# A transformer kernel on one core: normalised row, residual and code joined into one row for the MoE scatter and loads

### Which function is being tuned?

```python
x = x + _attn(x, ln1_w, ln1_b, conv_w, attn_w, proj_w, 16)
x = x + _moe(x, ln2_w, ln2_b, router_w, expert_wv, expert_proj)
...
def _moe(x, ln_w, ln_b, router_w, expert_wv, expert_proj):
    h = _layernorm(x, ln_w, ln_b)
    expert_idx = jnp.argmax(h @ router_w, axis=-1)
    out = jnp.zeros_like(x)
    for e in range(E):                       # E = 4
        gate_raw, value = jnp.split(h @ expert_wv[e], 2, axis=-1)      # 128 -> 2 x 512
        y = gate_raw * jax.nn.sigmoid(gate_raw) * value @ expert_proj[e]
        out = out + jnp.where((expert_idx == e)[..., None], y, 0.0)
    return out
```

### What was edited?

The two sorted arrays become one with rows of 257 words: normalised row, residual, code. The normalised rows (Y, HN) and the residual (XRES) become parts of one tile XN, so that one indirect DMA scatters a token's whole row and one load brings a block. The block rows have eight buffers in place of four and four, and the loops over blocks of VectorE and TensorE get a period of eight. The bf16 parts of q and k (kq) that used the space of Y move to the space of Pt, for which ScalarE waits for the last stores before attention.

```diff
--- before.py
+++ after.py
@@ -44,6 +44,8 @@
 TROWS = SROWS + 2
 HP = H // 2
 LANES = 4
+ROW = 2 * C + 1
+ROWS = 8
 
 PARAMS = ["w_norm", "lambda_log", "mix_k", "mix_v", "mix_r", "decay", "first", "ln_w", "ln_b",
           "ln1_w", "ln1_b", "ln2_w", "ln2_b", "conv0", "conv1", "conv2"]
@@ -157,8 +159,8 @@
     qk_dram = nc.dram_tensor("qk_parts", [2, 3, P, TOK], BF16, kind="Internal").ap()
 
 
-    sorted_in, sorted_res = ([nc.dram_tensor(f"{name}{g}", [GB * P, w], F32, kind="Internal").ap()
-                              for g in range(GROUPS_G)] for name, w in (("sorted_in", C), ("sorted_res", C + 1)))
+    sorted_rows = [nc.dram_tensor(f"sorted_rows{g}", [GB * P, ROW], F32, kind="Internal").ap()
+                   for g in range(GROUPS_G)]
 
     with ExitStack() as ctx:
         def sb(name, shape, dt=F32):
@@ -173,10 +175,10 @@
 
         X = sb("X", [P, NT, C])
 
-        XR = sb("XR", [P, NT, C + 1])
-        XRES = XR[:, :, 0:C]
+        XN = sb("XN", [P, NT, ROW])
+        Y, XRES = XN[:, :, 0:C], XN[:, :, C:2 * C]
+        HN = Y
         codes = sb("codes", [P, NT])
-        Y = sb("Y", [P, NT, C])
         V = sb("V", [P, NT, C])
         XA = V
         bn = sb("bn", [P, NT, 6])
@@ -219,9 +221,6 @@
         rot = mix
         full, rem = rv, uu
 
-        kq = Y[:].rearrange("p n c -> p (n c)").bitcast(BF16)[:, 0:2 * 2 * 3 * CH].rearrange(
-            "p (u n a t) -> p u n a t", u=2, n=2, a=3)
-
         stack_q = sb("stack_q", [P, LANES * HP * T // 2])
         QS = stack_q[:].bitcast(BF16).rearrange("p (l h t) -> p l h t", l=LANES, h=HP)
         W_up = stack_q[:, 0:E * 2 * FF]
@@ -230,13 +229,15 @@
         KS = stack_k[:].bitcast(BF16).rearrange("p (l h t) -> p l h t", l=LANES, h=HP)
         Vx = sb("Vx", [P, 2, 2, H, 32])
         Pt = sb("Pt", [P, PTS, 2 * CH])
+
+        kq = Pt[:].rearrange("p g c -> p (g c)").bitcast(BF16)[:, 0:2 * 2 * 3 * CH].rearrange(
+            "p (u n a t) -> p u n a t", u=2, n=2, a=3)
         M = sb("M", [P, 2, 2, H])
 
         mp = hp[:].rearrange("p u s t -> p (u s t)").bitcast(BF16)[0:H, 0:LANES * 2 * T].rearrange(
             "h (l r t) -> h l r t", l=LANES, r=2)
         yr = xs[:].rearrange("p u t c -> p u (t c)")
         rden = sb("rden", [P, 2, 2, 2, 4])
-        HN = Y
 
         used = [0]
 
@@ -252,9 +253,9 @@
             return a.rearrange(f"p ({' '.join(names)}) -> p {' '.join(names)}",
                                **{k: v for k, v in zip(names, shape)})
 
-        hs = late(LANES, C)
+        rows = late(ROWS, ROW)
+        hs, res = rows[:, :, 0:C], rows[:, :, C:ROW]
         hT, yo = late(2, C), late(LANES, C)
-        res = late(LANES, C + 1)
         row = late(LANES).bitcast(U32)
         xTg, sg, glu, gT = ta, tr, gv, ga
         before = sb("before", [P, P])
@@ -334,9 +335,7 @@
         s_cnt = sem("s_cnt")
         route_v = sem("route_v")
         scattered = [sem(f"scattered{g}") for g in range(GROUPS_G)]
-        scattered_res = [sem(f"scattered_res{g}") for g in range(GROUPS_G)]
-        s_hs = Lanes([sem(f"s_hs{u}") for u in range(LANES)], 16)
-        s_lres = Lanes([sem(f"s_lres{u}") for u in range(LANES)], 16)
+        s_rows = Lanes([sem(f"s_rows{u}") for u in range(ROWS)], 16)
         outputs = [sem(f"outputs{u}") for u in range(LANES)]
         s_bT, s_hT, s_up, s_silu, s_glu, s_gT, s_gTc, s_dn, s_yc = (
             signal(k) for k in ("s_bT", "s_hT", "s_up", "s_silu", "s_glu", "s_gT", "s_gTc", "s_dn", "s_yc"))
@@ -370,7 +369,7 @@
 
         @block.sync
         def _(sp):
-            for s in (s_st, s_ldst, s_mrow, s_hs, s_lres):
+            for s in (s_st, s_ldst, s_mrow, s_rows):
                 s.start(sp)
             for c in range(NCH):
                 sp.dma_start(X[:, c * TPC:(c + 1) * TPC, :], x_tiles[:, c * TPC:(c + 1) * TPC, :])\
@@ -386,8 +385,10 @@
 
             sp.wait_ge(prep_pool, 3)
             for g in range(GROUPS_G):
-                for to, w in ((sorted_in, C), (sorted_res, C + 1)):
-                    sp.dma_start(to[g].rearrange("(p n) c -> p (n c)", p=P), stack_q[:, 0:GB * w]).then_inc(zeroed, 16)
+                for n0, n1 in ((0, GB // 2), (GB // 2, GB)):
+                    sp.dma_start(sorted_rows[g].rearrange("(p n) c -> p n c", p=P)[:, n0:n1, :],
+                                 stack_q[:, 0:(n1 - n0) * ROW].rearrange("p (n c) -> p n c", c=ROW))\
+                      .then_inc(zeroed, 16)
 
             def load_stack(b, u, turn):
 
@@ -437,23 +438,12 @@
             sp.dma_start(W_up, w_up).then_inc(ld_e, 16)
             sp.dma_start(W_down[:], w_down).then_inc(ld_e, 16)
 
-            def block_rows(tensors, k):
-                return tensors[k // GB][k % GB * P:(k % GB + 1) * P, :]
-
-
-            for s in range(NB + 2):
-                if s < NB:
-                    u = s % LANES
-                    if s % GB == 0:
-                        sp.wait_ge(scattered[s // GB], 16 * GT)
-                    sp.wait_ge(s_bT.sem, s_bT.done(s - LANES) if s >= LANES else 2)
-                    sp.dma_start(hs[:, u, :], block_rows(sorted_in, s)).then_inc(s_hs.sems[u], 16)
-                if s >= 2:
-                    k = s - 2
-                    if k % GB == 0:
-                        sp.wait_ge(scattered_res[k // GB], 16 * GT)
-                    sp.wait_ge(s_yc.sem, s_yc.done(k - LANES) if k >= LANES else 2)
-                    sp.dma_start(res[:, k % LANES, :], block_rows(sorted_res, k)).then_inc(s_lres.sems[k % LANES], 16)
+            for k in range(NB):
+                if k % GB == 0:
+                    sp.wait_ge(scattered[k // GB], 16 * GT)
+                sp.wait_ge(s_yc.sem, s_yc.done(k - ROWS) if k >= ROWS else 2)
+                sp.dma_start(rows[:, k % ROWS, :], sorted_rows[k // GB][k % GB * P:(k % GB + 1) * P, :])\
+                  .then_inc(s_rows.sems[k % ROWS], 16)
 
             for u in range(LANES):
                 sp.wait_ge(outputs[u], 16 * ((NB - u + LANES - 1) // LANES))
@@ -560,11 +550,11 @@
 
             run_steps(pool, B, attend, 2, loop=False)
 
-            def scatter(rows, to, g, t, done):
+            def scatter(g, t):
 
                 pool.indirect_dma_start(
-                    out=to[g], out_offset=bass.IndirectOffsetOnAxis(ap=pos[:, t:t + 1], axis=0),
-                    in_=rows[:, t, :], in_offset=None).then_inc(done[g], 16)
+                    out=sorted_rows[g], out_offset=bass.IndirectOffsetOnAxis(ap=pos[:, t:t + 1], axis=0),
+                    in_=XN[:, t, :], in_offset=None).then_inc(scattered[g], 16)
 
             def add_streams(c):
 
@@ -578,17 +568,14 @@
                 add_streams(c)
             pool.wait_ge(route_v, ROUTED[0])
             for t in range(GT):
-                scatter(HN, sorted_in, 0, t, scattered)
-            for t in range(GT):
-                scatter(XR, sorted_res, 0, t, scattered_res)
+                scatter(0, t)
             pool.wait_ge(route_v, ROUTED[1])
 
             for k in range(NB):
                 if k < GT:
                     if k % TPC == 0:
                         add_streams((GT + k) // TPC)
-                    scatter(HN, sorted_in, 1, GT + k, scattered)
-                    scatter(XR, sorted_res, 1, GT + k, scattered_res)
+                    scatter(1, GT + k)
 
                 pool.wait_ge(s_yc.sem, s_yc.done(k))
                 pool.indirect_dma_start(
@@ -616,7 +603,7 @@
             def constants(c, u, turn):
 
                 copies = [(masks_b[:, k, :], masks[:, 0, :]) for k in range(4)]
-                copies += [(before_b[:], before[:]), (ones_b[:], ones[:, 0:P]), (XR[:, :, C], codes[:])]
+                copies += [(before_b[:], before[:]), (ones_b[:], ones[:, 0:P]), (XN[:, :, 2 * C], codes[:])]
                 if c == 0:
                     act.wait_ge(ld_w2, 16 * N_W2)
                     act.wait_ge(prep_pool, 1)
@@ -742,6 +729,8 @@
                 if isinstance(b, int) and b == B - 1:
                     take_outputs(b, 1)
 
+            for u in range(2):
+                s_st.wait_done(act, u, NCH // 2 - 1)
             run_steps(act, B, attend, 2, peel=2)
             out_f = lambda c: s_out.freed(NEW0["F"] + c)
 
@@ -1099,15 +1088,16 @@
                     .then_inc(s_glu.sem, 1)
 
             def block_out(k, u, turn):
-                s_lres.wait_done(dve, u, turn)
+                s_rows.wait_done(dve, u, turn)
+                v = u % LANES
                 if not isinstance(k, int) or k >= LANES:
-                    dve.wait_ge(outputs[u], 16 * turn)
-                dve.tensor_scalar(row[:, u:u + 1], res[:, u, C:C + 1], -1.0, float(TOK), ALU.mult, ALU.add)
+                    dve.wait_ge(outputs[v], 16 * (turn * (ROWS // LANES) + u // LANES))
+                dve.tensor_scalar(row[:, v:v + 1], res[:, u, C:C + 1], -1.0, float(TOK), ALU.mult, ALU.add)
                 dve.wait_ge(s_dn.sem, s_dn.done(k))
-                dve.tensor_tensor(yo[:, u, :], res[:, u, 0:C], ps[:, 6 + u % 2, 0:C], ALU.add).then_inc(s_yc.sem, 1)
-
-
```

(9 more changed lines are left out.)

### What did one profiled run look like?

How to read it: one execution, slowest core, us unless ns; L and a number is a source line. 1 busy time by engine, 2 the same in 40 slices (tenths; PEclk the granted TensorE clock), 3 DMA queues, 4 the chain that set the end, 5 groups by cost and what they waited for, 6 DMA issues and landing times.

```text
span 747.5 us, 13050 instructions
## 1 busy us (share of the span) xinstructions
PE 542.2 (73%) x3770; PEld 313.3 (42%) x3787; DVE 427.1 (57%) x1149; ACT 300.8 (40%) x489; POOL 309.3 (41%) x352
## 2 busy tenths in 40 slices
PE   1766255756586459988989888987826599869993
PEld 1433254423343223444434444436724366546662
DVE  6676788899575377666757777723672122212221
ACT  1655025732154240445545554581312144424441
POOL 1343503543177360334334343452057677732222
PEclk9898577988789765699989999996655799979998
DMA  7000600000024440021221222003012222121110
GB/s 199 0 0 1 268 1 0 1 1 0 0 93 123 136 141 16 20 65 53 60 64 49 65 61 62 26 14 158 0 33 63 82 75 83 59 61 52 53 43 6
DMA packets 57000, 42.81 MB, mean 57 GB/s; under 512 B 7919, under 2 KB 54386, under 8 KB 56192
## 3 DMA queue, kind: packets, MB, share of 16 engines
q1 hardware_dynamic: 51104, 34.40, 15.3%
q0 software_dynamic: 3264, 6.32, 2.4%
q10 hardware_dynamic: 2592, 1.61, 0.8%
HBM read 24.44 MB, written 17.99 MB: 57 GB/s over the span
## 4 chain that ended last, share of the span: by engine, by line
PE 30%; issue 19%; SPq 19%; POOL 12%; DVE 11%; ACT 4%; DMA 2%; DVEq 1%; POOLq 0%; ACTq 0%
SPq L399 15%; PE ps L1354 9%; PE ps L1370 4%; PE ps L1208 4%; SPq L426 3%; PE ps L1142 3%; POOL sorted_in L565 2%; POOL sorted_res L565 2%; PE ps L1260 2%; POOL XR L524 2%; ACT stack_k L765 2%; PE ps L1228 2%; DVE mix L927 2%; PE ps L1129 2%; DVE xs L853 2%
## 5 line engine op out<-in xcount | busy, mean ns | idle before, releaser
L995 DVE TENSOR_REDUCE M<-ps 128x2 f32<-128x512 f32 (+1 forms) x192 | 126.3, 685 | 56.5 <-PE ps L1208 54.7
L735 ACT ACTIVATE Pt<-ps 128x1024 f32<-128x1024 f32 x96 | 98.0, 1024 | 113.6 <-PE ps L1216 113.6
L549 POOL TENSOR_SCALAR_AFFINE_SELECT Pt<-Pt 128x512 f32<-128x512 f32 (+1 forms) x96 | 75.5, 787 | 143.9 <-ACT Pt L735 143.9
L1208 PE MATMUL ps<-stack_k,stack_q 48*128 48x256 bf16 (+1 forms) x512 | 83.5, 270 | 17.0 <-DMA stack_q<-hp 14.7
L1098 DVE TENSOR_TENSOR gv<-tr,ps 128x512 f32<-128x512 f32 x38 | 26.2, 688 | 115.8 <-ACT tr L771 115.8
L1354 PE MATMUL ps<-stack_q,stack_k 128*128 x152 | 80.6, 655 | 10.1 <-ACT stack_k L765 10.0
L1216 PE MATMUL ps<-stack_q,stack_k 50*128 50x128 bf16 (+1 forms) x512 | 74.2, 256 | 0.0
L1129 PE MATMUL ps<-ident,xs 128*128 128x128 f32 x128 | 24.6, 325 | 61.9 <-DVE xs L853 57.3
L1260 PE MATMUL ps<-Pt,Vx 128*32 128x128 f32 (+1 forms) x1024 | 64.5, 348 | 4.2 <-ACT xs L726 3.2
L594 POOL DMA_INDIRECT out<-stack_k x38 | 37.5, 987 | 67.3 <-DVE stack_k L1107 61.9
L1177 PE MATMUL ps<-ga,W_qk 128*128 128x512 f32 x64 | 41.9, 815 | 31.2 <-DVE mix L964 27.2
(11 more groups left out here) (152 smaller groups left out, 1053.7 us busy)
## 6 DMA issues: line engine op xcount, KB each, us to landing
qk_parts<-Y SPq DMA_DIRECT2D x16, 384.0 KB, 2.9
stack_q<-qk_parts SPq DMA_DIRECT2D x192, 32.0 KB
stack_k<-qk_parts SPq DMA_DIRECT2D x192, 32.0 KB
sorted_res<-stack_q SPq DMA_DIRECT2D x2, 1225.5 KB, 9.2
stack_k<-sorted_res SPq DMA_DIRECT2D x38, 64.5 KB, 1.9
sorted_in<-stack_q SPq DMA_DIRECT2D x2, 1216.0 KB, 6.8
stack_k<-sorted_in SPq DMA_DIRECT2D x38, 64.0 KB, 2.0
X<-in_x SPq DMA_DIRECT2D x8, 256.0 KB, 6.0
```

Of the source, the lines that this page charges most:

```text
L549: pool.affine_select(part, part, pattern=[[0, 2 * nh], [1, P]], compare_op=ALU.is_ge, fill=zero, base=0, channel_multiplier=-1).then_inc(s ...
L735: nc.scalar.activation(Pt[:, (NG * u + g) % PTS, :].rearrange("p (k n) -> p k n", k=2), ps[:, 2 + 2 * (g % 2):4 + 2 * (g % 2), :], ACT.Exp ...
L995: dve.tensor_reduce(to, src, AX_X, ALU.max).then_inc(s_max.sem, 1)
L1208: return pe.matmul(bank[:, k * w:(k + 1) * w], QS[rows, lane, pair, q], KS[rows, lane, pair, 0:w], start=False, stop=True, skip_group_chec ...
```

### What were the times without the change?

| | |
|---|---|
| time, median of 3 runs (lowest, highest) | 746.97 us (742.35, 750.32) |
| profiled execution: time, span | 749.26 us, 747.5 us |
| mean granted TensorE clock | 0.838 |
| busy: TensorE, VectorE, ScalarE, GpSimd | 542.2, 427.1, 300.8, 309.3 us |
| scatter of normalised rows (L565) | 32 of them, 31.2 us, mean 975 ns |
| output scatter (L594) | 38 of them, 37.5 us, mean 987 ns |
| up product (L1354) | 152 matmuls, 80.6 us |

### What happened to the run time?

New time over old: 0.9717, so faster.

The changed kernel takes 722.25 us (median of four runs, 719.07 to 727.55), the kernel before 748.64 us beside it (742.35 to 750.60). The ratio is estimated at 0.9717, 95% interval 0.9669 to 0.9765: about 21 us less, where the two medians lie 26.4 us apart. The profiled execution is the slowest of the four, 727.55 us; its span is 725.8 us (before 747.5), the mean granted TensorE clock 0.857 (before 0.838).

What follows compares the result with a forecast made beforehand. The prediction took the MoE blocks to lose time at two places where TensorE stands without rows: 747 - 10.7 (first place) - 9.3 (second place) + 0.5 (later landing) = 727.5 us, range 720 to 738.

Steps and rivals of the forecast that it cites:

- the 7.2 us that TensorE leaves: Second half's start: last scatter, 1.9 us after TensorE's step 17 plus 4.5 us to transpose, arrives just inside 7.2 us.
- the strongest way to a slower kernel: Scatter issue grows with bytes, to about twice 1.27 us; first block 20 us later, about 756 us; slower given 0.03.
- 0.5 was allowed: Start of the blocks: about 0.5 us added to the forecast for later landing of 257-word scatters.
- the first place: First half's blocks, load of block 3's rows behind block 0's residual: idle time and slow step, 10.7 us saved.
- at the second: Second half's rows, scattered late by GpSimd: TensorE idle 6.0 us plus 3.3 us slow step, 9.3 us saved.

### Why was the prediction right, and what it left out?

The prediction was 727.5 us with a range of 720 to 738, 19.5 us less than before; measured were 722.25 us, about 21 us less by the ratio, and a span shorter by 21.7 us. The main cause of the gain: TensorE no longer stands twice without rows, once for a load that was queued behind the wait for 16 late scatters, once for rows that GpSimd scattered late. Of the 21.7 us, 11.0 are at the first blocks and 8.7 at the change from the first to the second half. A step below is the time from one block's transpose on TensorE to the next. With both causes put back by scatters that nothing reads, and everything else of the change kept, the kernel took 742.92 us, a ratio of 0.9987 to the kernel before.

1. *At the start of the blocks, the load of block 3's rows stood in SyncE's queue behind the load of the first residual, which waited for 16 more scatters; idle time and slow step cost 10.7 us.* Right: measured are 8.35 us less from block 0 to block 3 and 2.65 us less in the step behind. Before, the load of block 3's rows went out at 590.08, though its rows had been scattered by 569.39. That the cost was the wait ahead of this load, and not GpSimd's work, is shown by two runs with 16 additional scatters there: with the load of block 3 waiting for them 734.11 us, with no load of the first half waiting for them 725.37 us. VectorE, too, waited in the kernel before, 7.30 us for the first residual; no run changed the order of the queue alone, so what that would have given back stays open.

2. *TensorE's clock falls in such idle times, and the next step is slow.* Right. Before, TensorE was idle for 8.09 us, the granted clock was 0.50 (1.2 GHz) when it came back, and the up product took 3.78 us; in the changed kernel the same product takes 1.98 us (2.4 GHz). The six idle times of 4.97 to 8.09 us that TensorE had between blocks, in four traces, each have a step of 5.6 to 6.9 us behind them, where 3.6 to 3.7 is usual; the 0.31 us left in the changed kernel leave the product at 1.98 us. The Trainium skill, "TensorE: Matmul & The Clock Gate", section "Loop structure matters more than you think", warns of just this pattern, a wait for a DMA of some microseconds ahead of a matmul that then runs cold; the traces agree, with 3.78 us for 1.98.

3. *In the loop GpSimd needed more per block than TensorE, so the second half's rows came late; 9.3 us.* Right in mechanism, with 8.7 us measured. With one more scatter per block in the changed kernel GpSimd's turn was 4.11 us against TensorE's 3.65, the idle time was 7.46 us and the kernel took 734.79 us. The smaller size is here: the prediction had the last scatter, 1.9 us behind the transpose of block 17 and 4.5 us ahead of that of block 19, arrive just inside the 7.2 us that TensorE leaves. It left out that the output of block 14 must be issued first, which takes GpSimd 0.99 us and 0.30 us to the next: the scatter started 3.08 us behind that transpose (638.43 for 635.35) and the transpose of block 19 came 4.70 us later, 7.8 us in all. So the rows came just outside, and the two steps at that place took 4.17 and 3.90 us for 3.65, 0.8 us in all.

4. *A scatter of 257 words costs GpSimd as much as one of 128.* Right: a mean of 976 ns against 975. This carried the forecast, for the strongest way to a slower kernel was that the cost grows with the bytes. The bytes show in the landing: 2.9 us after the issue in the median, for 2.2 with 128 words. The first block came 0.6 us later for it, where 0.5 was allowed.

5. *Loads, buffers, loops and aliases lie off the chain.* Right: with one scatter per tile but two loads per block, four buffers and the old loops the kernel took 724.58 us (0.9724). The aliases and the zero fill were not put back by themselves; they are in the kernel with both causes put back too, whose ratio of 0.9987 (0.9942 to 1.0033) leaves little for them.

6. The step that was missing: the sum ended with TensorE's last product. Behind the last piece of the chain of waits that ends the kernel the span is 2.6 us shorter as well (6.0 for 8.6 us). The traces show 11.0 + 8.7 + 2.6 - 0.6 = 21.7 us, so this term covers the 2.2 us beyond the predicted 19.5; the other misses, 0.3 us more at the first place and 0.6 us less at the second, nearly cancel. That the profiled execution took 727.55 us, the predicted figure, is luck: it is the slowest of the four.

What stays open: why the end grows with the number of indirect DMAs (below). The median is 5.25 us below the forecast, the traces account for 2.2 of it, and the rest is no more than the spread of the four runs (719.07 to 727.55 us).

### What carries over to other kernels?

Where one engine issues both early and late loads from one queue, look at what each load waits for: a load with a late wait delays all behind it, even those whose rows are long there. Here an indirect DMA cost GpSimd the same with 257 words per row as with 128 (0.98 us), so rows that go to the same place belong in one; the gain is what the issuing engine falls behind the loop, summed over the turns (14 turns of 4.11 us for 3.66), and each idle time removed gave back a slow step of TensorE besides (2.65 and 3.2 us). Undo such a cause in the finished kernel with work that nothing reads: that tells the wait from the work.

### What did the runs show of the hardware?

The end of the program, from the last piece of the chain to the end of the span, goes with the number of indirect DMAs that GpSimd issued in the whole kernel, whenever they ran. It does not go with what they moved: GpSimd's queue moved 6.32 MB both in the changed kernel and in the kernel before, and 7.37 MB in those with 86.

| kernel | indirect DMAs | behind the chain, us |
|---|---|---|
| changed | 70 | 6.01 |
| one scatter per tile, two loads per block | 70 | 6.03 |
| changed with 16 more scatters ahead of the loop, block 3's load waits | 86 | 7.36 |
| the same, block 3's load does not wait | 86 | 7.31 |
| changed with 16 more scatters in the loop | 86 | 7.36 |
| changed with all 32 more | 102 | 8.68 |
| before | 102 | 8.61 |

That is some 0.08 us for each, on top of its issue. The value for the kernel with 32 more was foretold from the others. The cause is not shown: the last output lands 2.1 us after its issue at 718.80 in the changed kernel, and from there to the end at 725.8 the trace has no instruction or DMA of the kernel. The Trainium skill, "Runtime: NRT & Kernel Launch", section "The ~15µs preamble/postamble breakdown", lists a reset of the DMA rings behind every kernel, at about 2 us with its barrier. No run here shows whether the 0.08 us belong to that.

The clock at the start of the blocks varied from run to run: from block 0's transpose to block 2's it took 7.4 to 7.8 us in three of the traces (7.69 in the changed kernel) and 9.55 to 9.56 us in the four others, as the lower clock lasted longer: the second up product took 3.77 to 3.78 us there and 1.98 us in the three. Block 0's transpose itself started at 571.90 and 572.49 us in the traces before and after the change and at 565.34 to 568.67 us in the five others. The reason is not shown, so stretches are compared here from that transpose on, and small differences of whole times are not explained.
